# Spreading the last recurrent jobs over the tiles of a graph layer, and normalising earlier into two buffers

**Trace summary.** How to read it: one execution, slowest core, us unless ns; L and a number is a source line. 1 busy time by engine, 2 the same in 40 slices (tenths; PEclk the granted TensorE clock), 3 DMA queues, 4 the chain that set the end, 5 groups by cost and what they waited for, 6 DMA issues and landing times.

```text
span 435.6 us, 8705 instructions
## 1 busy us (share of the span) xinstructions
PE 408.7 (94%) x2399; PEld 335.9 (77%) x2399; DVE 320.5 (74%) x858; ACT 316.9 (73%) x626; POOL 225.8 (52%) x242
## 2 busy tenths in 40 slices
PE   6899999998999999999999999999599999889984
PEld 6678888876778888999999989999577765443363
DVE  3888999788476667767556667777767889867766
ACT  3557777777887767777678787776568888869544
POOL 2446666678666554655555557888545456210000
PEclk9899999999999999999999999999989999999999
DMA  7800000000000000000000000000000000000027
GB/s 255 339 25 1 0 0 0 1 1 2 0 2 0 0 2 0 2 0 0 2 1 0 2 1 2 0 2 0 2 0 2 2 2 0 0 2 0 0 80 305
DMA packets 3626, 11.21 MB, mean 26 GB/s; under 512 B 784, under 2 KB 1168, under 8 KB 3216
## 3 DMA queue, kind: packets, MB, share of 16 engines
q1 hardware_dynamic: 3600, 10.90, 6.6%
HBM read 6.71 MB, written 4.19 MB: 25 GB/s over the span
## 4 chain that ended last, share of the span: by engine, by line
PE 54%; DVE 15%; issue 13%; POOL 8%; ACT 7%; POOLq 0%; ACTq 0%; DVEq 0%
PE ps L989 13%; PE ps L991 13%; PE ps L990 13%; PE ps L983 10%; ACT f_in L554 2%; POOL gates L496 2%; PE ps L1010 2%; DVE gates L840 2%; PE ps L1065 2%; ACT gates L577 2%; POOL turned L518 2%; DVE c L864 1%; DVE st L682 1%; ACT gates L559 1%; DVE ps L861 1%
## 5 line engine op out<-in xcount | busy, mean ns | idle before, releaser
L559 ACT ACTIVATE gates<-ps,lstm_bias 128x512 f32<-128x512 f32 (+2 forms) x264 | 138.8, 568 | 35.4 <-PE ps L991 31.3
L989 PE MATMUL ps<-h_hi,w_hi 128*128 (+3 forms) x264 | 86.0, 326 | 2.0 <-ACT gates L559 1.9
L840 DVE TENSOR_TENSOR gates<-gates 128x336 f32<-128x336 f32 (+2 forms) x64 | 48.6, 760 | 52.1 <-ACT gates L577 52.1
L990 PE MATMUL ps<-h_lo,w_hi 128*128 (+3 forms) x264 | 83.7, 317 | 0.0
L991 PE MATMUL ps<-h_hi,w_lo 128*128 (+3 forms) x264 | 83.6, 317 | 0.0
L989 PE MATMUL ps<-rec_hi,w_hi 128*128 (+3 forms) x240 | 80.1, 334 | 3.2 <-DVE rec_lo L781 3.2
L991 PE MATMUL ps<-rec_hi,w_lo 128*128 (+3 forms) x240 | 79.0, 329 | 0.0
L990 PE MATMUL ps<-rec_lo,w_hi 128*128 (+3 forms) x240 | 78.7, 328 | 0.0
L491 POOL TENSOR_TENSOR rec_lo<-gates,rec_hi 128x256 fp32r<-128x256 f32 (+5 forms) x48 | 44.6, 929 | 35.7 <-DVE rec_hi L844 35.7
L437 POOL TENSOR_TENSOR rstd<-var_eps,mhalf 128x4 f32<-128x4 f32 x32 | 32.5, 1015 | 47.1 <-ACT f_in L554 28.3
L989 PEld LDWEIGHTS ps<-h_hi,w_hi 128*128 128x128 f32 x264 | 50.0, 189 | 7.5 <-issue 2.3
(11 more groups left out here) (102 smaller groups left out, 771.3 us busy)
## 6 DMA issues: line engine op xcount, KB each, us to landing
out<-X SPq DMA_DIRECT2D x6, 512.0 KB, 2.8
X<-x SPq DMA_DIRECT2D x2, 1024.0 KB, 13.9
c<-lstm_w SPq DMA_DIRECT2D x1, 1792.0 KB, 10.1
X<-x SPq DMA_DIRECT2D x3, 512.0 KB, 8.8
out<-X SPq DMA_DIRECT2D x4, 256.0 KB, 2.1
X<-x SPq DMA_DIRECT2D x2, 256.0 KB, 3.1
graph_sb<-graph SPq DMA_DIRECT2D x1, 256.0 KB, 4.1
lin_sb<-lin_w SPq DMA_DIRECT2D x2, 128.0 KB, 2.1
```

Of the source, the lines that this page charges most:

```text
L559: nc.scalar.activation(dst, ps[:, k_bank, 0:n], func, bias=bias).then_inc(done, 1)
L840: nc.vector.tensor_tensor(gates[:, q, O_, 0:n], gates[:, q, O_, 0:n], gates[:, q, G_, 0:n], ALU.mult).then_inc(hid_ready, 1)
L989: nc.tensor.matmul(out_at, weight(0, m)[:, w], hi, start=start, stop=False)
L990: nc.tensor.matmul(out_at, weight(0, m)[:, w], lo, start=False, stop=False)
```

**Old kernel.**

| what | value |
|---|---|
| time, median of 3 runs | 436.81 us (435.18 to 437.37) |
| time of the profiled execution | 437.34 us |
| its span | 435.6 us |
| PE busy | 408.7 us (94%) |
| DVE busy | 320.5 us (74%) |
| ACT busy | 316.9 us (73%) |
| POOL busy | 225.8 us (52%) |

**Reference program.**

```python
h = relu(layernorm(x))
x = x + L0(h, adj)          # two graph convolutions, then LSTMs over windows of 2, 3 and 4 steps
h = relu(layernorm(x))
x = x + L1(h, adj)          # A_hat @ h, Linear(128, 256), batchnorm, relu, Linear(256, 128), batchnorm
...
def L0(h):
    h = relu(adj @ (h @ Wg0 + bg0)); h = relu(adj @ (h @ Wg1 + bg1))
    for p in 1..4:           # the last hidden state replaces entry p*w + p-1 of each window w
        h[:, p-1::p] = lstm_last(windows of p entries)
    return h
```

**Modification.** Job 2 now stands in front of tile 0, job 3 of tile 1, job 4 of tile 2, job 5 of tile 4, job 6 of tile 7 and job 7 of tile 10 (before: tiles 0, 2, 4, 6, 8, 10). In step n ScalarE normalises tile n-2 first and does the gates and the copies of that step after it, where before it normalised last. The normalised tile goes to `f_in` for even tiles and to the unused half of `c` for odd ones, and the wait for the A_hat product of the tile before is loosened by one tile. VectorE does the variance of tiles 0, 1 and 2 in their own step (tiles 3 on: in the step after, as before).

```diff
+JOB_AT = {0: 2, 1: 3, 2: 4, 4: 5, 7: 6, 10: 7}
...
+        def feature_entry(t, b):
+            if isinstance(t, int) and t >= NT and t % 2:
+                at = 256 + b % 2 * P
+                return c[:, b // 2, at:at + P]
+            return f_in[:, b, :]
...
-        def closing_loop(early, tile, engine, n_stages, unrolled=False):
...
+        def closing_loop(job_work, tile, n_stages):
+            for n in range(NT + n_stages - 1):
+                job = last_job(JOB_AT[n]) if n in JOB_AT else None
+                if job:
+                    job_work(job)
+                tile(n, n % 2, max(0, n - NT + 1), min(n, n_stages - 1), job)
...
                 act.wait_ge(ln_ready, n + 1)
-                at_least(act, agg_done, n)
+                at_least(act, agg_done, n if n < NT + 2 else n - 1)
                 for b in range(TB):
-                    a = nc.scalar.activation(f_in[:, b:b + 1, :], rows[:, :, b * P:(b + 1) * P], ACT.Relu,
+                    a = nc.scalar.activation(feature_entry(n, b), rows[:, 0, b * P:(b + 1) * P], ACT.Relu,
...
             def aggregate(n, u, first, last, job):                      # ScalarE
+                if first <= 2 <= last:
+                    normalise(X[:, ds(n - 2, 1), :], NT + n - 2)
+                if job:
+                    lstm_gates(job, last_buffers(job))
...
-                if job and u == 0:
+                if job:
                     tanh_cell(job)
-                if first <= 2 <= last:
-                    normalise(X[:, ds(n - 2, 1), :], NT + n - 2)
...
-                if first <= 1 <= last:                                  # VectorE
+                if first <= 1 <= last and n > 3:
                     variance(NT + n - 1)
                     hand_over(NT + n - 1)
                 if first == 0:
                     halves(n)
-                if job and u == 0:
+                if n < 3:
+                    variance(NT + n)
+                    hand_over(NT + n)
+                if job:
                     hidden(job)
...
-                    data_times(5, f_in, ahatT[:], agg_done)             # TensorE
+                    for b in range(TB):
+                        m = nc.tensor.matmul(ps[:, 5, b * P:(b + 1) * P], feature_entry(NT + n - 3, b), ahatT[:],
+                                             start=True, stop=True)
+                    m.then_inc(agg_done, 1)
```

More of the change, by code:

```diff
@@ L530, in rstd_and_turn @@
                     rstd_and_shift(NT + n - 1)
-            closing_loop(input_gate, rstd_and_turn, pool, 2, unrolled=True)
+            closing_loop(input_gate, rstd_and_turn, 2)
             for j in range(H1 + 1):
@@ L644, in aggregate @@
                     nc.scalar.activation(agg2[1 - u], ps[:, 5, :], ACT.Copy).then_inc(agg_ready, 1)
-                if job and u == 0:
+                if job:
                     tanh_cell(job)
-                if first <= 2 <= last:
-                    normalise(X[:, ds(n - 2, 1), :], NT + n - 2)
-            closing_loop(lambda job: lstm_gates(job, last_buffers(job)), aggregate, act, 6)
+            closing_loop(lambda job: None, aggregate, 6)
             def relu_y(t, k):
@@ L923, in aggregate @@
                         nc.vector.bn_stats(st1[:, k, ds(t, 1), :], y[:, k, ds(t, 1), :]).then_inc(y_stats, 1)
-            closing_loop(cell, aggregate, dve, 6, unrolled=True)
+            closing_loop(cell, aggregate, 6)
             scale_and_shift(0, vec1_sb, 0)
@@ L1081, in aggregate @@
                     at_least(pe, agg_ready, NT + n - 3)
-                    data_times(5, f_in, ahatT[:], agg_done)
+                    for b in range(TB):
+                        m = nc.tensor.matmul(ps[:, 5, b * P:(b + 1) * P], feature_entry(NT + n - 3, b), ahatT[:],
+                                             start=True, stop=True)
+                    m.then_inc(agg_done, 1)
                 if last >= 4:
                     first_linear(1)
-            closing_loop(last_products, aggregate, pe, 5, unrolled=True)
+            closing_loop(last_products, aggregate, 5)
             keep_busy(4, 12)
```

**Predicted.** In the closing loop TensorE was taken to set the pace where jobs stand, VectorE behind the last job. The terms -2.2 + 1.2 - 0.5 = -1.5 us gave 435.2 us, 80% range 431.5 to 438.7.

**Outcome.** Slower: a run takes 1.7% more time than it did.

The changed kernel takes 444.25 us in the median of four runs (442.82 to 444.62), against 436.0 us before (435.17 to 437.37): 1.0166 times as long, 95% interval 1.0134 to 1.0199. It is slower, by 7 to 8 us (the two medians taken by themselves are 8.25 us apart, a ratio of 1.0189). The profiled execution took 444.46 us, its span is 442.6 us (before: 437.34 and 435.6).

A forecast was written before the change was run, and what follows sets the result against it.

The forecast's parts named there:

- moving jobs 3, 4 and 5 forward puts PE 2.2 us ahead at tile 4: Start of the closing loop: PE through with job 5 at about 322 us, before at 321.4 without it; 2.2 us gained.
- VectorE's work for a job tile, some 4 us, limits the start: First job tiles: VectorE's hidden, cell, addition and statistics, some 4 us a tile, let the gaps fill only partly.
- two tiles without a job take 7.7 us once the normalisation is first: Closing loop, tiles without a job: 4.6 + 1.7 + 1.4, about 7.7 us for two tiles, 3.85 a tile.
- this costs 1.2 us over eight tiles: Eight tiles without a job: 3.85 us a tile against 3.7 before, a loss of about 1.2 us.
- the ring: Closing loop: addition, normalisation, copies, linears and the transposition two tiles on, 3.85 us a tile where no job stands.
- the second buffer shortens the drain by 0.5 us: Drain: the second buffer takes out the wait for the A_hat product, about 0.5 us gained.
- The rival I named: Closing loop: clock falls during job 5, chain over two tiles 4.1 us a tile; about 439.5 us; slower by over 0.5%: 0.23.

**Why the prediction was wrong.**

The forecast was 435.2 us, 1.5 us faster; 444.25 us was measured, against 436.0 before. The main cause of the slowdown is the new place of ScalarE's normalisation, first in its step. Put back to the end of the step, with all else of the change kept, the kernel took 437.88 us beside 438.02 us for the kernel before. With the jobs put back instead and the normalisation left first, it took 446.09 us. Below, the mark is the addition of each tile to X, which every later step of the tile needs.

**That moving jobs 3, 4 and 5 forward puts PE 2.2 us ahead at tile 4 (wrong, the step that failed).** The sum took PE's place as the mark: through with job 5 at 322 us, where PE before was at 321.4 without that job's 2.86 us of products. Even by this mark it was too hopeful. PE was through at 323.8 us, 0.5 us ahead and not 2.2, with the clock down for a time in both executions; where the same program kept the clock it was through at 322.8. And PE's lead did not reach the tiles: tile 0's addition stands at the same time in both kernels, but tile 4's came 4.9 us later than before, at 327.58 instead of 322.69. ScalarE must do job 5's gates before VectorE can do its cell, and the addition stands behind the cell. The sum had no term for gates that stand behind a normalisation pass, as they do in the new order, and this pass waited for rstd, the pass before it and a product: VectorE stood idle 4.93 us, where before it stood idle 2.22 us ahead of the cell of tile 4's step. With the gates alone moved in front of the normalisation the kernel took 441.8 us beside 438.02 for the kernel before (ratio 1.0092, where the changed kernel's is 1.0166), 2.5 to 3.2 us less than the changed one. In two executions that both kept the clock, the way from tile 0's addition to tile 4's was 16.25 us with the gates first and 18.74 us with them behind.

**That VectorE's work for a job tile, some 4 us, limits the start (the period was longer than the work).** Tiles 1 and 2 took 4.8 us each, their additions came at 307.57, 312.35 and 317.14, though VectorE was busy for only 3.7 us of each. A job's second gate waits for VectorE's hidden product of the job before (ScalarE idle 1.91 us in job 3), and that stands behind a whole tile's addition and statistics. With the normalisation last the same 4.8 us are there (307.41, 312.19, 316.98), so this belongs to the places of the jobs. Up to tile 4 it costs 3.4 us (18.50 against 15.08). Between tiles 4 and 10, with one job less, 2.8 us come back (25.95 against 28.73). So the spreading, with the buffers and early variances that came with it, moves nothing: 437.88 us beside 438.02.

**That two tiles without a job take 7.7 us once the normalisation is first (right).** The prediction saw a ring of waits: an addition, the normalisation behind it, the copies, the linears, and the transposition for the addition two tiles on, 3.85 us a tile. The additions of tiles 12 and 14 are 7.74 us apart. One round in the timeline of the changed kernel:

```profile
364.47 0.69 DVE L904 TENSOR_TENSOR X<-ps,X 128x512 f32<-128x512 f32 x1 [0.28 <-PE ps L1079]
...
372.21 0.69 DVE L904 TENSOR_TENSOR X<-ps,X 128x512 f32<-128x512 f32 x1 [0.27 <-PE ps L1079]
...
373.88 1.01 POOL L434 TENSOR_TENSOR rstd<-var_eps,mhalf 128x4 f32<-128x4 f32 x1 [0.98 <-DVE var_eps L701]
...
375.20 1.65 ACT L551 ACTIVATE c<-X,shift,rstd 128x128 f32<-128x128 f32 x4 [0.74 <-POOL shift L436]
...
376.11 0.69 DVE L904 TENSOR_TENSOR X<-ps,X 128x512 f32<-128x512 f32 x1 [0.34 <-PE ps L1079]
...
376.76 1.05 ACT L637 ACTIVATE y<-ps 128x512 f32<-128x512 f32 x2
...
377.48 1.10 PE L1068 MATMUL ps<-h,lin_sb 128*128 128x512 f32 x2 [0.51 <-ACT y L637]
```

Addition, rstd, normalisation, copy of y, linear: in each round DVE, POOL, ACT and PE stand idle in turn, each waiting for the one before. The Trainium skill, "PSUM — Partial Sum Buffer", section "Engine vs sequencer instructions", states that the queues of ScalarE, VectorE and GpSimd are strictly first in, first out, and that matmuls complete in program order. The trace agrees: the copy of y at 376.76 starts when the pass begun at 375.20 lets go of ScalarE, though the linears it copies were done by 375.7 us.

**That this costs 1.2 us over eight tiles (mis-sized).** I compared 3.85 with 3.7 us a tile before. The 3.7 was misread: the window of 14.81 us for four tiles begins behind tile 11's addition and ends at the start of tile 15's. From addition to addition it is 15.42 us (355.33 to 370.75), 3.86 a tile, as long as the 3.87 of the changed kernel; from tile 10 to 15 it is 19.33 against 19.55 us. That the two are equal is chance. Before, one small VectorE instruction there was held for 1.57 us instead of 0.16 (shown in the last section), and the other tiles took 3.44 to 3.64 us; the ring costs about as much as that one wait did. With half of each normalisation pass left out, and no wait of that length, both orders took 3.55 us a tile. What I left out altogether is what tiles 4 to 10 could have been. With two jobs instead of three and the normalisation last they take 25.95 us; with it first, 28.98, and 28.98 again in a kernel that has it first only up to step 10. That is 3.0 us, and moving the gates alone gives next to none of it back (28.76): what is left as its cause is the copies and tanh behind the pass.

**That the second buffer shortens the drain by 0.5 us (wrong sign).** It became 1.7 us longer, 14.53 against 12.84 us. In the timeline of the changed kernel:

```profile
382.20 1.65 ACT L551 ACTIVATE c<-X,shift,rstd 128x128 f32<-128x128 f32 x4
...
384.71 0.58 ACT L646 ACTIVATE agg<-ps 128x512 f32<-128x512 f32 x1
385.41 1.06 PE L1068 MATMUL ps<-agg,lin_sb 128*128 128x512 f32 x2
...
386.31 1.05 PE L1086 MATMUL ps<-ahatT,c 128*128 128x128 f32 x8
...
390.64 0.59 DVE L877 BATCH_NORM_AGGREGATE bn_mv<-st 128x2 f32<-128x96 f32 x1
```

The last tile was normalised by 383.85 us, but its product began at 386.31. In PE's order it stands behind the linear of the tile before, and that waited for a copy behind the pass. Before, the last product began at 378.80 us, 0.41 us after PE had run out of work, as soon as its operand was there:

```profile
378.80 1.16 PE L983 MATMUL ps<-ahatT,f_in 128*128 128x128 f32 x8 [0.41 <-ACT f_in L554]
```

The buffer took away a wait that the order had replaced with a longer one. With the old order from step 11 on, the drain was 12.49 us and the kernel took 440.88 us beside 437.24 for the kernel before.

**The rival I named** (clock down during job 5 and a ring of 4.1 us a tile, 439.5 us) had the right side, but not the cause. The clock fell in the profiled executions of both kernels, before and changed, so it is no part of the 7.0 us between their spans. Nor did a better clock bring the time back with the normalisation last: those ten executions had a mean granted clock of 0.985 to 0.996, the four of the changed kernel 0.994 to 0.998. And the ring was 3.87 us a tile, not 4.1.

Of the 6.9 us between the profiled executions with the normalisation first and last (83.07 against 76.19 us from the first addition to the aggregate), 1.5 lie before tile 4, 3.0 up to tile 10, 0.3 up to tile 15 and 2.0 in the drain. Not tried: whether tile 1's normalisation could start without waiting for tile 0's product (ScalarE's idle 3.19 us; the change loosens that wait only from tile 2 on), and the second buffer or the early variances each by itself.

**What to carry to other kernels.**

Moving an instruction to the front of an in-order engine's turn moves everything else of that turn behind its operands. Before doing it, list what stands behind it, and who waits for that; here a pass of 1.65 us put gates and copies behind a chain through three engines. A second buffer takes away only the wait for the buffer; if operands come late, the earlier place just makes the engine wait in front of work that was ready. And measure progress by the instruction that all later work needs (here the addition to X), not by how far the busiest engine has come.

**What the runs showed of the hardware.**

The fall of TensorE's clock at the start of this loop comes and goes. In the changed kernel PE stood idle 2.45 us before the transposition at 317.97 us, and the granted clock went down to 0.50, the 1.2 GHz level. In the kernel that has the normalisation last from step 11 on, which is the same program up to there, PE stood idle 2.50 us at the same place, and the clock stayed at 1.00. Up to tile 4's addition this is worth 1.3 us (20.01 against 18.74 us). The kernel before took 435.24 and 435.55 us in the two of 14 runs on one chip whose mean granted clock was 0.999, and 437.11 to 439.95 us in the twelve at 0.986 to 0.996. That is as much as many changes are worth, so a single profiled execution is compared with another only after a look at the clock.

A small VectorE instruction can be held for the whole of a GpSimd one. The timeline of the kernel before, in its last tiles:

```profile
359.52 1.60 POOL L518 TENSOR_TENSOR turned<-h_hi,h_lo 128x384 f32<-128x384 f32 x1
359.57 1.57 DVE L689 TENSOR_TENSOR half<-st 128x4 f32<-128x4 f32 x1
...
361.07 0.15 DVE L690 TENSOR_TENSOR half<-st 128x4 f32<-128x4 f32 x1
```

The subtraction of 4 numbers a partition, otherwise 0.16 us, took 1.57 and ended with the GpSimd instruction that had started 0.05 us before it. The Trainium skill, "SBUF — State Buffer", section "SBUF: two separate sides", describes the port pair that VectorE and GpSimd share as an exclusive lock held for the whole instruction, which a VectorE operation with two SBUF inputs contends for against a GpSimd operation that reads SBUF. The trace agrees here. It put 1.4 us between two additions of the tail before: they are 4.88 us apart, their neighbours 3.44 to 3.64. In the changed kernel no such instruction of the last five tiles was held, and the additions came evenly, 3.82 to 3.91 us apart.
